# Routing one turn earlier, expert slots begun inside the last shared turns, empty slots spread, and two tiles ahead of a layer's first up projection

**Profiler page.** One profiled execution on the slowest core, in us unless ns is written; L12 is line 12 of the kernel. 1 busy time (PEld: TensorE's weight loads), 2 busy tenths in 40 slices (PEclk: granted clock), 3 DMA queues, 4 the chain that ended last, 5 costly groups with the idle time before them and its releaser, 6 DMA issues.

```text
span 1250.2 us, 20764 instructions
## 1 busy us (share of the span) xinstructions
PE 1035.4 (83%) x6015; PEld 951.8 (76%) x6016; DVE 818.6 (65%) x988; ACT 547.5 (44%) x831; POOL 556.8 (45%) x408
## 2 busy tenths in 40 slices
PE   0158799999947998998946999998867999999991
PEld 0057688889837998888935999998756989999981
DVE  7969999993956685657843678764855474322571
ACT  3324555552135463555633454523125465323571
POOL 7646556640036677766650344420023353444321
PEclk9998899999977999999986999999887999999997
DMA  5401111111267555455556111001248597655686
GB/s 188 169 26 43 40 42 47 50 51 51 98 225 189 111 144 91 88 135 156 119 136 223 51 43 51 35 36 50 89 156 232 149 283 184 151 99 86 161 247 169
DMA packets 49843, 146.74 MB, mean 117 GB/s; under 512 B 7248, under 2 KB 7248, under 8 KB 49744
## 3 DMA queue, kind: packets, MB, share of 16 engines
q1 hardware_dynamic: 28368, 93.19, 21.3%
q0 software_dynamic: 21376, 52.44, 21.0%
HBM read 106.02 MB, written 39.58 MB: 116 GB/s over the span
## 4 chain that ended last, share of the span: by engine, by line
PE 39%; DMA 23%; DVE 20%; issue 9%; POOL 6%; ACT 2%; ACTq 1%; SPq 0%; POOLq 0%; DVEq 0%
PE h L1201 7%; PE h L1202 7%; PE h L1203 7%; DMA out_x<-yb,slot_i 6%; DMA out_x<-xacc_raw,slot_i 6%; DVE rec L797 4%; DMA x_d<-xacc_raw,slot_i 4%; PE Y L1221 4%; DMA x_d<-yb,slot_i 4%; PE Y L1217 4%; PE Y L1218 4%; DVE fwd L784 2%; PE XT L1192 2%; PE GT L1209 2%; PE LG L1189 2%
## 5 line engine op out<-in xcount | busy, mean ns | idle before, releaser
L1201 PE MATMUL h<-w_hi,xTh 128*128 128x352 f32 x1112 | 378.8, 341 | 12.2 <-DVE xTl L814 6.4
L1202 PE MATMUL h<-w_lo,xTh 128*128 128x352 f32 x1112 | 365.8, 329 | 0.0
L1203 PE MATMUL h<-w_hi,xTl 128*128 128x352 f32 x1112 | 364.6, 328 | 0.0
L1201 PEld LDWEIGHTS h<-w_hi,xTh 128*128 128x128 f32 x1112 | 216.8, 195 | 16.6 <-DVE xTl L814 8.5
L1202 PEld LDWEIGHTS h<-w_lo,xTh 128*128 128x128 f32 x1112 | 216.7, 195 | 0.0
L1203 PEld LDWEIGHTS h<-w_hi,xTl 128*128 128x128 f32 x1112 | 215.5, 194 | 0.0
L436 POOL DMA_INDIRECT bTs<-base_d,slot_i x84 | 94.0, 1119 | 200.8 <-DVE slot_i L1025 168.2
L1217 PE MATMUL Y<-w_hi,gTh 128*128 128x512 f32 x417 | 166.2, 399 | 19.5 <-ACT gTh L542 17.9
L1218 PE MATMUL Y<-w_lo,gTh 128*128 128x512 f32 x417 | 164.9, 395 | 0.0
L822 DVE TENSOR_TENSOR gTl<-GT,gTh 128x384 fp32r<-128x384 f32 x148 | 81.6, 551 | 125.9 <-ACT gTh L542 125.2
L844 DVE TENSOR_TENSOR w_lo<-xacc_raw,w_hi x60 | 105.2, 1778 | 65.4 <-ACT w_hi L585 63.1
(11 more groups left out here) (170 smaller groups left out, 1628.9 us busy)
## 6 DMA issues: line engine op xcount, KB each, us to landing
xacc_raw<-in_wts SPq DMA_DIRECT2D x60, 704.0 KB, 6.0
xacc_raw<-in_wts SPq DMA_DIRECT2D x30, 768.0 KB, 6.1
kb<-in_kt POOLq DMA_DIRECT2D x32, 256.0 KB, 3.0
base_d<-yb SPq DMA_DIRECT2D x32, 256.0 KB, 2.0
xacc_raw<-in_x SPq DMA_DIRECT2D x16, 256.0 KB, 6.0
x_d<-xacc_raw SPq DMA_DIRECT2D x16, 256.0 KB, 2.4
xacc_raw<-x_d SPq DMA_DIRECT2D x16, 256.0 KB, 9.3
out_x<-xacc_raw SPq DMA_DIRECT2D x16, 256.0 KB, 2.4
```

The lines of the kernel that those rows point to most:

```text
L1201: nc.tensor.matmul(ps_[par][:, 0:F], hi, w_hi[:, at:at + F], start=(c == 0), stop=False)
L1202: nc.tensor.matmul(ps_[par][:, 0:F], hi, w_lo[:, at:at + F], start=False, stop=False)
L1203: last = nc.tensor.matmul(ps_[par][:, 0:F], lo, w_hi[:, at:at + F], start=False, stop=(c == C - 1))
```

**Timings so far.**

- time, median of 3: 1250.49 us (1246.99 to 1252.15)
- profiled execution, time: 1252.26 us
- profiled execution, span: 1250.2 us, mean granted clock 0.941
- TensorE busy: 1035.4 us (83%)
- VectorE busy: 818.6 us (65%)
- ScalarE busy: 547.5 us (44%)
- GpSimd busy: 556.8 us (45%)
- chain that ended last: PE 39%, DMA 23%, DVE 20%, issue 9%, POOL 6%

**Task.**

```python
def mixer(r, k, v, w, u, time_emb):      # r = x; k = v = fside, (4, 512, 512)
    tf = sigmoid(sum(time_emb, -1))
    decay = exp(-exp(w)) * (0.5 + 0.5 * tf)
    ek = exp(minimum(k, 30)); ekv = ek * v
    # nf, df: recurrence a = a*decay + ekv (ek) over the tokens; nb, db: the same backwards
    euk = exp(minimum(u + k, 30))
    base = sigmoid(r) * (nf + nb - ekv + euk * v) / maximum(df + db - ek + euk, 1e-8)
    return base * (0.8 + 0.2 * tf)

def moe(X):                              # 2048 tokens x 512, inner width 352, top 2
    # layer 0: 8 experts, sigmoid scores; layer 1: 14 experts, softmax(|cls * silu(gate)|)
    y = sum over the two chosen experts of weight * ((silu(X @ W1) * (X @ W3)) @ W2)
    shared = (silu(X @ sw1) * (X @ sw3)) @ sw2      # width 704, every token
    return y + shared

x = x + moe0(mixer0(x, fside, fside, ...))
x = x + moe1(mixer1(x, fside, fside, ...))
```

**Modification.**

`ROUTE` is turn 23, where the routing began in turn 24; the last tiles' mixer outputs are finished in turns 22 and 23, and marking the rows shares a turn with placing the tokens. The last two shared turns carry the up projections of slots 0 and 1 where earlier turns carry that of turn h+2, with the slot tiles' transposes and splits. The second expert's up weights are requested in turn 30, and the last tile's shared sum is added and stored within slot 0. Of the empty slots, one stands at the end of each group of five from the front, instead of all of them ahead. At a layer's start two tiles of x pass before the first up projection; the logits and transposes of tile 0 and two more tiles of x follow it.

```diff
--- before.py
+++ after.py
-        finish_in = {t: 2 * t - 3 for t in range(2, NT - 2)} | {NT - 2: HALVES - 8, NT - 1: HALVES - 8}
+        finish_in = {t: 2 * t - 3 for t in range(2, NT - 3)} | {NT - 3: HALVES - 10, NT - 2: HALVES - 9, NT - 1: HALVES - 9}
+        ROUTE = HALVES - 9
         split_in = {t: 2 * t - 3 for t in range(2, NT)}
         through = {h: [] for h in range(-1, HALVES)}
-        through[-1] = [("x", t) for t in range(4)] + [("fin", 0)]
+        through[-1] = [("x", 0), ("x", 1), ("fin", 0), ("x", 2), ("x", 3)]
         through[0].append(("fin", 1))
+        for t in range(4, NT):
+            through[2 * (t - 4)].append(("x", t))
         for t in range(2, NT):
             through[finish_in[t]].append(("fin", t))
-        for t in range(4, NT):
-            through[2 * (t - 4)].append(("x", t))
...
+                    if h == HALVES - 2:
+                        second = sp.value_load(chosen[0:1, 1:2], min_val=0, max_val=E - 1)
+                        for p in UP_PIECES:
+                            sp.wait_ge(dw_lo, W[l] + 2 * NP + p + 1)
+                            load_w(l, second, p, ex_in[l])
                     if h > 0 and h % 2 == 0:
                         store_acc(l, h // 2 - 1)
-                    if h == HALVES - 5:
+                    if h == ROUTE + 3:
 
                         sp.wait_ge(routed, l + 1)
                         first = sp.value_load(chosen[0:1, 0:1], min_val=0, max_val=E - 1)
                         for p in range(NP):
                             sp.wait_ge(dw_lo, W[l] + NP + p + 1)
                             load_w(l, first, p, dw_in)
-                store_acc(l, NT - 1)
-                second = sp.value_load(chosen[0:1, 1:2], min_val=0, max_val=E - 1)
-                for p in range(NP):
+                for p in DOWN_PIECES:
                     sp.wait_ge(dw_lo, W[l] + 2 * NP + p + 1)
                     load_w(l, second, p, ex_in[l])
+                store_acc(l, NT - 1)
...
+            iota(fifth[:, :].rearrange("p (a b) -> p a b", b=5), [[1, SM // 5], [0, 5]])
+            iota(in_fifth[:, :].rearrange("p (a b) -> p a b", b=5), [[0, SM // 5], [1, 5]])
...
-                    for t in range(4):
+                    for t in range(2):
                         part(l, "x", t)
                 else:
 
@@ -619,15 +627,15 @@
                         static_hi(m)
                     exps(3, 1)
                     start_unit(2)
-                    for t in range(2, 4):
-                        part(l, "x", t)
                     static_hi(2 * NP - 1)
                     exps(4, 0)
                     start_unit(3)
                 split_tile(l, 0)
-                part(l, "fin", 0)
                 split_tile(l, 1)
                 silu(U[l], 0)
+                part(l, "fin", 0)
+                for t in range(2, 4):
+                    part(l, "x", t)
                 if l:
                     for m in range(NP, 2 * NP):
...
                     scale_point(h, 1)
-                    if h + 2 < HALVES:
-                        silu(h + (U[l] + 2), h % 2)
+                    if h == HALVES - 3:
+                        act.wait_ge(h3_ps, U[l] + HALVES - 1)
+                        for m in range(2 * NP, 2 * NP + UPP):
+                            static_hi(W[l] + m)
+                    if h == HALVES - 2:
+                        split_slot(l, 1, 1)
+                    if h == HALVES - 1:
+                        act.wait_ge(unit_done, U[l] + HALVES - 1)
+                        for m in range(2 * NP + UPP, 3 * NP):
+                            static_hi(W[l] + m)
+                        split_slot(l, 2, 0)
+                        split_w(l, 0, UP_PIECES, changed(0))
+                    silu(h + (U[l] + 2), h % 2)
                     scale_point(h, 2)
                     for kind, t in through[h]:
                         part(l, kind, t)
+                    if h == HALVES - 3:
+                        split_slot(l, 0, 0)
                     for point in range(3):
                         n, some = turn_parts(l, h, point)
                         if 3 in some and n + 1 < NW:
@@ -670,17 +691,9 @@
 
                 for h in range(HALVES):
                     turn(h)
-                    if h == HALVES - 8:
+                    if h == ROUTE:
                         route(l)
...
                     if x_of:
                         split_slot(l, s + 3, 1 - par)
+                    if isinstance(s, int) and s == 0:
+                        split_w(l, 1, UP_PIECES, changed(1))
                     if silu_of:
                         split_w(l, s + 2, UP_PIECES, ahead)
                     split_w(l, s, DOWN_PIECES, here)
...
-                for s in range(2):
-                    split_slot(l, s, s)
-                silu(u0, 0)
-                split_slot(l, 2, 0)
-                split_w(l, 0, UP_PIECES, changed(0))
-                silu(u0 + 1, 1)
-                split_w(l, 1, UP_PIECES, changed(1))
...
-                at = tabf[:, DOWNCODE, 0:NS]
+                at, is_used, tmp = tabf[:, DOWNCODE, 0:NS], slot_f[:, 0, 0:NS], slot_f[:, 1, 0:NS]
                 link(nc.vector.tensor_scalar(unused[:, :], ends[:, E - 1:E], -1.0, float(NS), ALU.mult, ALU.add))
-                link(nc.vector.tensor_scalar(at, iota_s[:, 0:NS], unused[:, :], None, ALU.subtract))
+                nc.vector.tensor_scalar(tmp, fifth[:, 0:NS], unused[:, :], None, ALU.is_lt)
+                link(nc.vector.tensor_scalar(at, fifth[:, 0:NS], unused[:, :], None, ALU.min))
+                link(nc.vector.tensor_tensor(at, iota_s[:, 0:NS], at, ALU.subtract))
+                link(nc.vector.scalar_tensor_tensor(tmp, in_fifth[:, 0:NS], 4.0, tmp, ALU.is_equal, ALU.mult))
+                link(nc.vector.tensor_scalar(is_used, at, ends[:, E - 1:E], None, ALU.is_le))
+                link(nc.vector.tensor_tensor(is_used, is_used, tmp, ALU.is_gt))
...
+                link(nc.vector.tensor_scalar(pos_i[:, :], pos_i[:, :], 2, None, ALU.logical_shift_right))
+                link(nc.vector.tensor_copy(pos2[:, :], pos_i[:, :]))
+                link(nc.vector.scalar_tensor_tensor(slot_s[:, :], pos2[:, :], unused[:, :], slot_s[:, :], ALU.min, ALU.add))
...
-                    k = h - (HALVES - 8)
+                    k = h - ROUTE
                     if k == 0:
                         route_scores(l)
                     if k in (0, 1):
@@ -1098,27 +1111,26 @@
                         place_tables(l)
                     if k == 3:
                         place_tokens(l)
+                        mark_rows(l)
                     if k == 4:
-                        mark_rows(l)
+                        mark_slots(l)
                     if k == 5:
-                        mark_slots(l)
-                    if k == 6:
+                        know_slots(l)
+                    if h == HALVES - 3:
                         for m in range(2 * NP, 2 * NP + UPP):
                             static_lo(W[l] + m)
-                        know_slots(l)
+                        split_slot(l, 0, 0)
+                    if h == HALVES - 2:
+                        split_slot(l, 1, 1)
+                    if h == HALVES - 1:
+                        for m in range(2 * NP + UPP, 3 * NP):
+                            static_lo(W[l] + m)
+                        split_slot(l, 2, 0)
+                        split_w(l, 0, UP_PIECES, changed(0))
 
                 for h in range(HALVES):
                     turn(h)
-                for m in range(2 * NP + UPP, 3 * NP):
-                    static_lo(W[l] + m)
-                add_shared(l, NT - 1)
                 u0 = U[l] + 2 * NT
-                for s in range(2):
-                    split_slot(l, s, s)
-                gate(u0, 0)
-                split_slot(l, 2, 0)
-                for s in range(2):
-                    split_w(l, s, UP_PIECES, changed(s))
 
...
+                    if isinstance(s, int) and s == 0:
+                        add_shared(l, NT - 1)
                     for part in mid:
                         wkv_part(n, w_par, q, part)
                     split_g(s + u0)
                     if x_of:
                         split_slot(l, s + 3, 1 - par)
+                    if isinstance(s, int) and s == 0:
...
+                def turn(h):
+                    transpose_g(h + U[l], h % 2)
+                    if h + 2 < HALVES:
+                        shared_up(h + 2)
+                    else:
+                        s = h + 2 - HALVES
+                        code = load(UPCODE, s)
+                        transpose_slot(l, s + 1, s + 1)
+                        pe.wait_ge(dw_lo, W[l] + 2 * NP + UPP)
+                        slot_up(s, s, code)
+                    if h == ROUTE + 2:
+
+                        pe.wait_ge(rt_dve, 2 if l == 0 else 7)
+                        n = NT * EXPERTS[l]
+                        nc.tensor.matmul(LG[:, 0:n], before[:, :], both[:, 0:n], start=True, stop=True)
```

(59 more changed lines are left out.)

**Outcome.** Run time went up by 2.8%.

The change made the kernel slower: 1288.41 us, median of 4 (1277.92 to 1293.67), against 1251.32 us; the ratio is 1.0277, 95% interval 1.0234 to 1.0319, so about 35 us more (37 by the medians). The profiled execution has a span of 1291.7 us at a mean granted clock of 0.939 (before 1250.2 us and 0.941). TensorE is busy 1043.5 us against 1035.4 with the same 6015 matmuls, so about 8 of the 41.5 us between the two profiled spans are matmuls that took longer, and the rest is waiting.

The account below looks back on a forecast made before the run. The prediction saw TensorE idle before the first slots, with the chained scatter-adds as a second bound beside it. It summed 10 + 12 + 4 - 4 = 22 us off, rounded up by 1 for the low clock: 1227 us, range 1206 to 1245.

Parts of the forecast that it names:

- both gaps: TensorE's holes between the last shared turn and first expert slots, 13.2 us and 11.9 us, forecast to mostly close.
- 10 us for layer 0 and 12 for layer 1: Time forecast saved around the first expert slots; 12 because layer 1's empty slots no longer all come first.
- scatter-adds must start earlier: The scatter-add chain beside TensorE takes about the slot's own time, so must start earlier: put at 10 us per layer.
- The layer start: At the layer boundary, an earlier first up projection, with two tiles less and no logits ahead, saves 4 us, once.
- the merged turn: In the routing, marking rows joins the turn placing tokens, which becomes longer than TensorE's: 2 us lost per layer.
- The case against: Scatter-adds stay the bound, empty slots cost one each, longer routing turns eat the rest: 1256 us; no separate chance given.

**Why the prediction was wrong.**

**The main cause.** The time went up by 35 us, where 23 less had been forecast and a slower kernel was given a chance of 0.08. About 30 of the 35 us go with the place of the empty slots. The first expert has one single slot in each layer. In the kernel before, the empty slots in front of it need no weights, and the loads and splits of the next experts run beside them. The change took these slots away from the front, so slot 1 needed the second expert at once: its up projection stood 7.54 us for the split, and ScalarE stood 6.60 us for the third expert's load ahead of the first output's copy, on which the first scatter-add waits: it came 24.4 us later in layer 0, and only 0.7 us later with the empty slots back in front. Over the whole kernel TensorE's waits for split weights of experts grew from 3.0 to 26.2 us; what makes up the rest of the 30 is not told apart. Two runs show the cause from two sides. With the empty slots put back in front and all else kept, the kernel took 1255.67 us (ratio to before 1.0037), and these waits came to 2.8 us. With the same device program, but the experts handed over so that the first has seven and four slots, it took 1262.64 us with 7.5 us of these waits, where the kernel before took 1258.81 with that order: the change then costs 0.4%, or 5 us.

**The step that failed.** The prediction saw that the slot tiles, the empty slots and the second expert's weights come one after another between the shared turns and the first slots, and it had both gaps mostly close by starting with used slots ("10 us for layer 0 and 12 for layer 1"). It put the wait for the next expert's weights at nothing. The empty slots were the cover for it: moved away alone, in the kernel before, they cost 13.5 us (1264.14 against 1250.8), and together with the rest of the change some 30. Whether a slot needs new weights hangs on how many tokens its expert has, and that was not looked up; it is in the inputs. That scatter-adds must start earlier was right, but 10 us earlier was forecast in each layer, and they started 24.4 and 42.8 us later.

**The gaps do close where the weights are covered, but nothing is won.** With the empty slots in front, the stretch from the last shared turn to slot 1 is 11.1 and 10.2 us shorter than before, 21.3 in sum, where the prediction had 22. That the size agrees is in part luck, since some of the work of this stretch only moved ahead of it. In the same run the start of layer 0 up to its turn 22 and the passage to layer 1's first turn are 4.8 and 3.1 us longer and turns 22 to 31, which hold the routing, 6.3 and 6.9 us longer, 21.1 in sum: the layer start, the routing and the slots' transposes that now stand in these turns took all of it back.

**The layer start was mis-sized, with the wrong sign.** 4 us off were forecast; alone it cost about 6 us (ratio 1.0049; 1260.12 against 1252.75). The first up projection of layer 1 came 4.9 us after the first transposes instead of 10.0, but the second, whose weights ScalarE splits behind the moved tiles, came 20.2 us after them instead of 18.3. Layer 0 pays as well: its turn 22 came 3.9 us later. The prediction followed only the first up projection.

**The routing was mis-sized.** 2 us in each layer were forecast for the merged turn; alone the new routing lengthened turns 22 to 31 by 5.0 and 4.6 us and the kernel by about 6 us (ratio 1.0049; 1259.40 against 1252.75), as earlier slot lists gave 2.6 and 1.7 us back. TensorE now waits there for VectorE's add of the shared sum, which even turns alone have, 3.5 and 10.3 us, where it waited 2.0 and 8.8 us for the split of g. That is 1.5 us more in each layer; the rest is short waits and matmuls that took longer, and no run tells the merging from the shift to even turns.

**The case against** said 1256 us with the scatter-adds as the bound. The time went far beyond that, and for another reason: from first to last scatter-add the changed kernel took 272.8 and 296.2 us, against 278.9 and 297.4. The pace did not slow; the start was late.

**The clock.** The wait also slowed what came behind it. After the wait of 7.54 us the matmuls of the up projection came 0.29 us apart at a granted clock of 0.50 (375 to 380 us), and then 0.16 us apart at 1.00 (381 to 394 us), the levels 1.2 and 2.4 GHz. The Trainium skill (TensorE: Matmul & The Clock Gate, Part 1: The HAM clock gate) says that the idle array runs at 1.2 GHz and that activity releases it to 2.4; these rows agree. Over the whole kernel the same 6015 matmuls took TensorE 1043.5 us instead of 1035.4.

**What stays open.** The kernel with the empty slots in front was 5 us slower than before. Its trace shows 8.8 us more in layer 1's slots (289.3 against 280.5), all of it before slot 20. TensorE waited there 7.4 us for the gathers of slots' rows, against 1.5, and the same matmuls took 275.0 us instead of 271.5. Why the gathers came late no run isolates. Nor does a run isolate how the moved empty slots, 13.5 us alone, came to some 30 together with the rest. In layer 0 the third expert's weights were requested 19.4 us after the last shared turn's copy of the transposed g, against 14.0 with the empty slots moved alone, because the last shared store stood in between; that is a reading of the rows.

**What to carry to other kernels.**

Empty or cheap work at the head of a pipeline may be what covers the loads behind it: before moving it, ask what the first real items need and how soon, from the data and not from the mean. When work is pulled forward in an engine's queue, follow what stood behind it there, as the last shared store and the third expert's request did here, and the second up projection's weights at the layer start. If closing two gaps wins 21 us, run alone each thing that was moved to make room for it; here two such moves cost 6 us each alone, and together they took back the whole gain.
